# V's projections ahead of and between the folded keys, and a later subtraction on GpSimd, in a gated cross-attention and feed-forward block

**Trace summary.** One profiled execution on the slowest core, in us unless ns is written; L12 is line 12 of the kernel. 1 busy time (PEld: TensorE's weight loads), 2 busy tenths in 40 slices (PEclk: granted clock), 3 DMA queues, 4 the chain that ended last, 5 costly groups with the idle time before them and its releaser, 6 DMA issues.

```text
span 192.1 us, 4473 instructions
## 1 busy us (share of the span) xinstructions
PE 187.0 (97%) x1757; PEld 165.1 (86%) x1757; DVE 135.8 (71%) x308; ACT 102.2 (53%) x225; POOL 110.6 (58%) x142
## 2 busy tenths in 40 slices
PE   7998999999999999999999999999999999999994
PEld 2977898888899888988899888988898889899993
DVE  1769985977999889547996599536994675328353
ACT  3637762328967244709877044809875066347260
POOL 2568779978499826704597026704598066315640
PEclk9999999999999999999999999999999999999999
DMA  5999400001000000003000000003000000020001
GB/s 186 346 410 411 192 2 3 2 0 58 0 0 3 0 0 5 0 0 113 0 3 0 0 3 0 0 0 114 0 5 0 0 3 0 0 102 14 0 3 55
DMA packets 4196, 9.77 MB, mean 51 GB/s; under 512 B 464, under 2 KB 1104, under 8 KB 4176
## 3 DMA queue, kind: packets, MB, share of 16 engines
q1 hardware_dynamic: 3744, 8.84, 12.3%
q10 hardware_dynamic: 432, 0.66, 1.0%
HBM read 7.39 MB, written 2.10 MB: 49 GB/s over the span
## 4 chain that ended last, share of the span: by engine, by line
PE 96%; DVE 2%; ACT 1%; issue 0%; DVEq 0%; ACTq 0%
PE hid L1123 45%; PE hid L1109 13%; PE aux L1171 13%; PE hid L1078 7%; PE aux L1017 3%; PE aux L996 3%; PE aux L1209 2%; PE aux L1090 2%; PE aux L1029 2%; PE hid L1038 1%; PE aux L1179 1%; PE aux L1010 1%; PE hid L1223 1%; PE hid L1179 1%; PE hid L1189 1%; PE hid L1047 1%
## 5 line engine op out<-in xcount | busy, mean ns | idle before, releaser
L467 POOL TENSOR_TENSOR T_lo<-diff_T,T_hi 128x512 f16<-128x512 f32 x28 | 31.5, 1157 | 11.6 <-ACT T_hi L553 11.6
L477 POOL TENSOR_TENSOR h_lo<-diff_T,h_hi 128x512 f16<-128x512 f32 x20 | 23.1, 1163 | 11.2 <-ACT diff_T L569 11.0
L1123 PE MATMUL hid<-T_lo,S 128*128 128x256 f16 (+1 forms) x192 | 26.2, 259 | 0.0
L1123 PE MATMUL hid<-T_hi,S 128*128 128x256 f16 (+1 forms) x192 | 26.2, 259 | 0.0
L1109 PE MATMUL hid<-nT_hi,W 128*128 128x256 f16 (+1 forms) x128 | 21.9, 259 | 0.0
L1109 PE MATMUL hid<-nT_lo,W 128*128 128x256 f16 (+1 forms) x128 | 21.9, 259 | 0.0
L461 POOL TENSOR_TENSOR h_lo<-r,h_hi 128x512 f16<-128x512 f32 x7 | 8.1, 1158 | 21.5 <-ACT h_hi L574 21.4
L567 ACT ACTIVATE h_hi<-diff_T 128x512 f16<-128x512 f32 x20 | 12.5, 627 | 12.8 <-DVE diff_T L869 12.6
L538 ACT ACTIVATE r<-hid 128x512 f32<-128x512 f32 x14 | 8.3, 590 | 20.6 <-PE hid L1109 20.6
L1123 PEld LDWEIGHTS hid<-T_lo,S 128*128 128x128 f16 x192 | 17.3, 98 | 1.6
L1123 PEld LDWEIGHTS hid<-T_hi,S 128*128 128x128 f16 x192 | 17.3, 98 | 1.6
(11 more groups left out here) (173 smaller groups left out, 437.4 us busy)
## 6 DMA issues: line engine op xcount, KB each, us to landing
out<-x_sb SPq DMA_DIRECT2D x7, 256.0 KB, 2.3
k_sb<-k SPq DMA_DIRECT2D x3, 512.0 KB, 8.8
xT_sb<-xT SPq DMA_DIRECT2D x3, 512.0 KB, 13.0
x_sb<-x SPq DMA_DIRECT2D x3, 512.0 KB, 12.2
xT_sb<-xT SPq DMA_DIRECT2D x2, 256.0 KB, 7.2
wfc_bfc_sb<-wfc_bfc SPq DMA_DIRECT2D x1, 384.0 KB, 7.1
wkT_sb<-wkT ACTq DMA_DIRECT2D x1, 256.0 KB, 3.6
wvT_sb<-wvT SPq DMA_DIRECT2D x1, 256.0 KB, 4.5
```

The costliest lines, as they stand in the source:

```text
L467: nc.gpsimd.tensor_tensor(lo[group(c, q)], diff[name][group(c, q)], hi[group(c, q)], ALU.subtract).then_inc(operand_lo[name], step_of(c))
L477: nc.gpsimd.tensor_tensor(h2[1][at], total[name][group(c, u)], h2[0][at], ALU.subtract).then_inc(out_lo[name], step_of(c))
L1123: last = nc.tensor.matmul(product_ps(c, name, u)[:, m], weights[:, k, tile * P:(tile + 1) * P], operand[features][i][:, k, 0:width_of(c)], ...
```

**Starting point.**

| | before |
|---|---|
| median of 3 executions | 193.86 us (193.43 to 193.91) |
| the profiled execution | 193.84 us, span 192.1 us |
| TensorE matmul busy | 187.0 us, 97% of the span |
| VectorE busy | 135.8 us, 71% |
| ScalarE busy | 102.2 us, 53% |
| GpSimd busy | 110.6 us, 58% |
| granted TensorE clock | 1.00 |
| loads and stores | 9.77 MB, nearly all loads in the first 22 us |

**Computes.**

```python
def xattn(query, key, key_mask, Wq, bq, Wk, bk, Wfc, bfc):
    q = query @ Wq.T + bq
    c = (key @ Wk.T + bk).reshape(bs, timesteps, 2, dim)
    k, v = c[:, :, 0], c[:, :, 1]
    scores = jnp.einsum('bqd,bkd->bqk', q, k)
    scores = jnp.where(key_mask[:, None, :], -jnp.inf, scores)
    out = jnp.einsum('bqk,bkd->bqd', jax.nn.softmax(scores, axis=-1), v)
    return out @ Wfc.T + bfc

def ffn(x, k0, k1, k2, s0, s1, s2):       # dense(k, x) = x @ where(k, 1.0, -1.0)
    h = jnp.concatenate([x, -x], axis=-1)
    h = jax.nn.relu(s0 * dense(k0, h)) * 2    # 512 -> 1024
    h = jax.nn.relu(s1 * dense(k1, h)) * 2    # 1024 -> 1024
    return s2 * dense(k2, h)                  # 1024 -> 256

x = x + tanh(g_xattn) * xattn(layernorm(x), ctx, mask, Wq, bq, Wk, bk, Wfc, bfc)
x = x + tanh(g_ffn) * ffn(layernorm(x), k0, k1, k2, s0, s1, s2)
```

**Change tried.**

- The warm-up is 7 matmuls of 512 columns instead of 9.
- In SyncE's queue V's weights come before the second half of Wq instead of behind it; the loads further back keep their places.
- TensorE projects V's first block directly behind K's two blocks, ahead of the folding of K into G, and V's second block between the two steps of the folding, behind `qb`. Before, they stood behind the folding and between the two first score tiles.
- ScalarE evacuates V's first block before it centres the second half of Wq.
- VectorE evacuates G's second block before it forms `key_bias`.
- GpSimd's second subtraction for W0 (k = 1) waits until the first rows are normalised (`xn_done`), so W1's pieces stand behind both. Before, both subtractions ran as soon as k0 was there, and only W1's pieces waited for the rows.

```diff
--- before.py
+++ after.py
@@ -22,7 +22,7 @@
 HALVES = T // TB
 UNITS = NC + 1
 HALF = CHUNK // HALVES
-WARM_UP = 9
+WARM_UP = 7
 EARLY = T + TB
 NF = 4
 Q = KH // 4
@@ -324,8 +324,8 @@
         @block.sync
         def _(sp):
             sp.dma_start(ctx_small_sb[:], ctx_small).then_inc(ctx_in, 16)
+            sp.dma_start(wvT_sb[:], wvT).then_inc(wv_in, 16)
             sp.dma_start(wq_sb[:, 1], wq[:, 1]).then_inc(wq_in[1], 16)
-            sp.dma_start(wvT_sb[:], wvT).then_inc(wv_in, 16)
             sp.dma_start(xT_sb[:, 0, 0], xT[:, 0, 0]).then_inc(xT_in[0], 16)
             sp.dma_start(wfc_bfc_sb[:], wfc_bfc).then_inc(wfc_in, 16)
             sp.dma_start(k0_sb[:], k0).then_inc(k0_in, 16)
@@ -425,9 +425,10 @@
                     n = then(nc.gpsimd.tensor_scalar(k0_half[:, i, k], k0_sb[:, i * KD + k, H // 2:], 1.0, 0.0,
                                                      ALU.mult, ALU.add))
                 pool.wait_ge(pool_step, n)
+                if k == KD - 1:
+                    pool.wait_ge(xn_done[0], TB)
                 nc.gpsimd.tensor_tensor(W0[:, k, H // 2:], k0_half[:, 0, k], k0_half[:, 1, k],
                                         ALU.subtract).then_inc(W0_second_done, 1)
-            pool.wait_ge(xn_done[0], TB)
             for i in range(2):
                 pool.wait_ge(k1_in[i], 16)
                 for k in range(KH):
@@ -635,6 +636,7 @@
             for m in range(KD):
                 act.wait_ge(K_mm, m + 1)
                 nc.scalar.activation(KT[:, m], ps_K[m], ACT.Identity, bias=cols[:, m:m + 1]).then_inc(KT_done, 1)
+            value_columns(0)
             act.wait_ge(wq_mean_done, KD)
             nc.scalar.activation(wqc[:, 1], wq_sb[:, 1], ACT.Identity,
                                  bias=wq_mean[:, 1, 1:2]).then_inc(wqc_second_done, 1)
@@ -642,7 +644,6 @@
             root(queries, 0)
             act.wait_ge(G_mm, 1)
             nc.scalar.activation(G[:, 0], ps_G[0], ACT.Copy).then_inc(G_done, 1)
-            value_columns(0)
             value_columns(1)
             exponentials(0, [0])
             copy_probsT(0)
@@ -962,10 +963,10 @@
                                     ALU.add).then_inc(wqc_done, 1)
             dve.wait_ge(x_in[0], 16)
             variance(queries, 0)
+            dve.wait_ge(G_mm, 2)
+            V.tensor_scalar(G[:, 1], ps_G[1], 1.0, None, ALU.mult).then_inc(G_second_done, 1)
             dve.wait_ge(qb_mm, 1)
             V.scalar_tensor_tensor(key_bias[:], mask_sb[:], MASKED, ps_qb, ALU.mult, ALU.add).then_inc(key_bias_done, 1)
-            dve.wait_ge(G_mm, 2)
-            V.tensor_scalar(G[:, 1], ps_G[1], 1.0, None, ALU.mult).then_inc(G_second_done, 1)
             softmax_scale(0)
             softmax_max(0, [0])
             evacuate_V2(0)
@@ -1216,6 +1217,8 @@
             for m in range(KD):
                 product(ps_K[m], lambda k: wkT_sb[:, k, m * P:(m + 1) * P],
                         lambda k: ctxT_sb[:, k]).then_inc(K_mm, 1)
+            pe.wait_ge(wv_in, 16)
+            project_V(0)
             for k in range(KD):
                 pe.wait_ge((wqc_done, wqc_second_done)[k], 1)
                 pe.wait_ge(KT_done, k + 1)
@@ -1228,8 +1231,7 @@
                     pe.wait_ge(bq_wide_done, KD)
                     pe.wait_ge(KT_done, KD)
                     product(ps_qb, lambda k: bq_wide[:, k], lambda k: KT[:, k]).then_inc(qb_mm, 1)
-            pe.wait_ge(wv_in, 16)
-            project_V(0)
+                    project_V(1)
             pe.wait_ge(G_done, 1)
             pe.wait_ge(G_second_done, 1)
             pe.wait_ge(xT_in[0], 16)
@@ -1237,8 +1239,6 @@
                 for k in range(KD):
                     last = query_score(ps_first_scores[i], 0, 0, i, k)
                 last.then_inc(first_scores_mm, 1)
-                if i == 0:
-                    project_V(1)
             pe.wait_ge(wfc_in, 16)
             pe.wait_ge(VT_done, KD)
             fold_values(0)
```

**Estimate beforehand.** TensorE, busy for 97% of the span, was taken to bound the kernel. Gains of 0.1 us (earlier start) and 0.6 us (freed normalisation) less 0.2 us (later W1) made 0.5 us, so 193.4 us, range 192.8 to 194.2.

**After the run.** About level: a run takes 0.32% more time than it did.

| | before | after |
|---|---|---|
| median of 12 executions each | 193.91 us (193.43 to 194.26) | 194.41 us (194.09 to 194.83) |
| ratio | | 1.0032, 95% interval 1.0022 to 1.0042 |
| the profiled execution | 193.84 us, span 192.1 us | 194.13 us, span 192.3 us |

The kernel became slower by 0.3% (the medians differ by 0.50 us), where 0.5 us of gain was forecast.

What follows compares the result with a forecast made beforehand.

Steps and rivals of the forecast that it cites:

- TensorE bounds the kernel, and the preamble pays only through the first unit: Whole kernel: TensorE is busy for 97% of the span, so preamble gains stay only if the first unit starts earlier.
- An earlier start and V's new place are worth 0.1 us, as the loads set the pace: Preamble: the early score tile needs transposed x, landing at 11.6 us, so little reaches the rows; 0.1 us gained.
- Freeing the first normalisation is worth 0.6 us: First row normalisation: 1012 ns under GpSimd's subtraction, the other 402 ns; moving the subtraction behind the rows gains 0.6 us.
- The price is a later GpSimd, 0.2 us at W1: Second layer: W1's fifth piece ready at 21.1 to 21.7 us, wanted by TensorE at 21.3; 0.2 us given back.
- The strongest way to lose: a shorter warm-up leaves the projections at the lower pace: Projections after the warm-up: 2 us more at TensorE's lower pace, scores later than x, 194.6 us; no chance of its own.

**Why the prediction was wrong.**

The forecast was 193.4 us, 0.5 us less than before. Measured were 194.41 us against 193.91, a ratio of 1.0032.

**The main cause: GpSimd's late subtraction meets VectorE's W0 subtractions.** The change made GpSimd's second subtraction for W0 wait until the first rows are normalised. VectorE goes on to its own W0 subtractions at that same moment. In the changed kernel's profile GpSimd's subtraction starts at 16.64 us, VectorE's middle one at 16.75 us, and that one takes 1378 ns where the others take about 415. So TensorE reached the lo matmuls (the first layer's matmuls with `nT_lo`, the low part of the normalised rows) 0.78 us later than in an execution in which nothing was held. It took that long in all three profiles with GpSimd's subtraction released by the rows. Moving that one subtraction in the kernel before, and nothing else, gave a ratio of 1.0024 (1.0004 to 1.0043); the full change without it gave 0.9986 (0.9965 to 1.0007), while with it the kernel is at 1.0032. When GpSimd waited until VectorE's subtractions were over, they took 413 to 417 ns (that kernel then lost time elsewhere, waiting for W1). So it is the overlap that lengthens them.

The Trainium skill, page "SBUF — State Buffer", section "Who interferes with whom", says that a VectorE instruction with two inputs in SBUF contends with a GpSimd instruction that reads SBUF, and that whichever starts first keeps the shared ports while the other is blocked. By that rule the trace agrees, in both directions. In the kernel before, GpSimd's first W1 piece began at 16.77 us beside VectorE's W0 subtractions and took 1.36 us, where the fastest took 757 ns:

```profile
16.77 1.36 POOL L438 TENSOR_SCALAR W<-k_sb,weight_scale 128x512 f16<-128x512 uint8 x1 [0.59 <-DVE xn L848]
```

Point by point:

- *TensorE bounds the kernel, and the preamble pays only through the first unit.* Right. From the first normalisation on, seven of the eight profiled executions (of the two kernels and their variants) fall on two levels 0.6 us apart, so what the preamble wins or loses there stays to the end, but for some 0.15 us (below).
- *An earlier start and V's new place are worth 0.1 us, as the loads set the pace.* The runs show no gain, and they can't show one of 0.1 us. With the old and the new order the first normalisation began at the same 15.55 us, in two executions in which the second half of transposed x landed at 12.1 and 11.9 us. The load set the pace only in the first of them, where the early score tile began at 12.14 us; with the new order TensorE came to that tile at 12.01 us from its own work. The warm-up alone gave 1.0004 (0.9982 to 1.0027), and putting V's second block back into its old place brought no gain. The change with GpSimd's subtraction at its old place is at 0.9986, but its interval includes 1. V's blocks had filled time in which TensorE waited for others. Taken away from there, they left a wait of 0.46 us for G.
- *Freeing the first normalisation is worth 0.6 us.* Right in size, but only for an execution like the one that it was read from. Where GpSimd's early subtraction began 0.28 us ahead of the normalisation, it held it (1012 and 1016 ns). There the whole 0.6 us reaches TensorE: from the start of the first normalisation to the hi matmuls (the first layer's with `nT_hi`) are 2.68 us in the kernel before and 2.08 in the changed one. Where the subtraction began 0.91 or 1.42 us ahead, it held nothing (at most 415 ns), and there was nothing to win.
- *The price is a later GpSimd, 0.2 us at W1.* This is the step that turned the sign. The forecast let GpSimd be slowed by VectorE (a start of W1 at 17.3 to 17.9 us; it was 17.84), and put the other way round at nothing. But VectorE was held, 0.97 us, with W0 and `nT_lo` behind it on TensorE's path: that made the way to the lo matmuls 0.78 us longer (3.75 us against 2.97 with nothing held). The wait for W1's fifth piece did not arise, as TensorE itself came late: it began the second layer at 21.93 us instead of 20.8. That wait was priced too low as well. GpSimd's first W1 piece took 1.18 us beside VectorE, and the fifth was ready at 22.04 us. Had VectorE not been held, TensorE would have begun the second layer at about 21.15 us and wanted that piece at about 21.6, so some 0.4 us would have gone there (an estimate from these starts).
- *The strongest way to lose: a shorter warm-up leaves the projections at the lower pace.* The slow start occurred with seven warm-up matmuls (K's eight matmuls took 2.39 us with the shorter warm-up alone), but the time did not move (1.0004), and in the profile of the changed kernel they took 1.29 us. It is not the cause.

**The sum as it came out.** From the first normalisation to the lo matmuls the way was 3.57 us with the early subtraction and a hold, 2.97 us without one, and 3.75 us with the late subtraction. About 0.15 us is made up later: the second-layer group that TensorE runs while GpSimd's second batch of W1 ends has its lo part 1.06 us behind its hi part in the kernel before, 0.93 in the changed one. Over the whole execution the late subtraction costs nothing against an execution with the hold (178.58 and 178.55 us) and 0.6 us against one without (177.98 and 177.93 us). Comparing only the first profiles of the two kernels hides this: their 0.29 us is 0.24 us of later rows and 0.05 us of the rest, while the medians differ by 0.50 us.

**What stays open.** How often the kernel before escapes the hold is not counted: both of its own profiles show it. That it escapes in part of its executions is an inference: were it always held, the late subtraction alone should cost nothing, since an execution with either hold ends some 178.55 us after the first normalisation begins. It cost 0.24%, 0.47 us of the 0.6, which would make it about three in four. That estimate is loose, as the interval (1.0004 to 1.0043) allows from 0.08 to 0.8 us. What decides it is the distance between GpSimd, which starts when k0 has landed, and the rows. The two profiles without a hold had both the shorter warm-up and a slow start of TensorE (K's eight matmuls took 2.39 and 2.24 us, against 1.42 and 1.22 with the hold). But the shorter warm-up isn't needed. With the subtraction late as the only edit and nine warm-up matmuls, GpSimd had its operands at 15.04 us and the first normalisation began at 16.13. An early subtraction starts 0.09 us behind its operands, so it would have been 1.0 us ahead, far enough to hold nothing. Nor is the slow start needed: with only V's second block put back, K's matmuls took 1.43 us, and an early subtraction would have been 0.9 us ahead. Both are estimates, from single executions.

**What to carry to other kernels.**

Before moving an instruction of GpSimd out of the way of one VectorE instruction, list what VectorE runs at the new place: a release by the very event after which VectorE goes on made the overlap happen in three profiles of three, where with the release by a load it happened in two of four. Take a term from a contention only after asking whether it is there in every execution; a start-to-start distance of 0.28 us that hangs on when loads land is no constant (it was 0.91 and 1.42 us in other executions). And work that fills a wait costs nothing where it stands: moving V's blocks ahead opened a wait of 0.46 us for G that the kernel before did not have.

**What the runs showed of the hardware.**

- The pace of TensorE's first real matmuls differs between executions at the same recorded granted clock of 1.00. K's eight f32 matmuls took 1.42, 1.22 and 1.91 us with nine warm-up matmuls and 1.29, 1.43, 2.24, 2.39 and 1.85 us with seven. In the slowest case, the kernel before with only a shorter warm-up, they start 0.26 us apart (5.25, 5.51, 5.77, 6.03 us), twice the 0.13 us of the later products of the same shape, as between the levels of 1.2 and 2.4 GHz. The warm-up matmuls ran at the lower one, by their 0.43 us for 512 columns, where the second layer takes 0.11 us for 256. In the executions with the slow start the rows came some tenths of a microsecond later (15.70 to 16.13 us, against 15.31 to 15.56), as much as the whole effect studied here.
- The recorded length of a GpSimd instruction is longer than its hold on VectorE. In the first profile of the kernel before, VectorE's normalisation ended at 16.32 us and needs 0.41 us, so it got going at 15.91 us, 0.27 us before the recorded end of GpSimd's subtraction (16.18). In the kernel with the shorter warm-up alone that subtraction ran from 14.79 to 15.95 us, and a normalisation starting at 15.70 us was not held at all.
- V's weights ahead in SyncE's queue delayed a load of ScalarE's queue: the first half of Wq landed 4.3 us after its issue instead of 3.9. It was 3.8 or 3.9 us in all four profiles with the old order of loads and 4.2 to 4.5 in all four with the new one. In the changed kernel TensorE waited 0.23 us for VectorE's centred copy of it. The Trainium skill, page "DMA: Bandwidth & Descriptors", section "Issuing engines are not separate DMA queues", says that transfers issued by different engines run on the same 16 DMA engines and interleave. The trace agrees with that.
